# Segment placement in a gated cross-attention and expert kernel: steps moved behind their producers, dense products moved to other banks

**Profiler page.** How to read it: one execution, slowest core, us unless ns; L and a number is a source line. 1 busy time by engine, 2 the same in 40 slices (tenths; PEclk the granted TensorE clock), 3 DMA queues, 4 the chain that set the end, 5 groups by cost and what they waited for, 6 DMA issues and landing times. The chain is left out here.

```text
span 1428.7 us, 22889 instructions
## 1 busy us (share of the span) xinstructions
PE 1198.4 (84%) x6360; PEld 1012.3 (71%) x6360; DVE 1011.0 (71%) x5131; ACT 565.5 (40%) x1505; POOL 908.1 (64%) x876
## 2 busy tenths in 40 slices
PE   5678877987987788898887987997798798888899
PEld 3466766875776777676776876786687577676798
DVE  6878885677868666777775677777567786766643
ACT  1345444432433633333353433334443343363343
POOL 3776776576566747656664665747557655674774
PEclk9799998999998989899898998999899999998999
DMA  4332321232211123222122231212123222111321
GB/s 151 109 103 85 92 65 43 80 101 71 77 55 55 49 76 93 84 64 81 49 56 60 69 107 51 75 45 57 42 78 96 72 80 60 48 42 45 89 88 49
DMA packets 109727, 103.33 MB, mean 72 GB/s; under 512 B 46920, under 2 KB 83912, under 8 KB 109152
## 3 DMA queue, kind: packets, MB, share of 16 engines
q0 software_dynamic: 69120, 59.53, 15.5%
q1 hardware_dynamic: 40048, 42.21, 9.1%
q10 hardware_dynamic: 432, 0.14, 0.0%
HBM read 264.64 MB, written 4.19 MB: 188 GB/s over the span
## 5 line engine op out<-in xcount | busy, mean ns | idle before, releaser
L466 POOL DMA_INDIRECT rows<-in_table,idx x864 | 895.3, 1036 | 506.2 <-issue 319.9
L1121 PE MATMUL ps_g<-rows,diag 128*128 128x256 f32 x1728 | 467.7, 423 | 18.2 <-ACT diag L922 18.2
L922 ACT ACTIVATE diag<-consts_sb,w 128x128 f32<-128x128 f32 x891 | 283.4, 390 | 335.7 <-DVE w L730 331.6
L1121 PEld LDWEIGHTS ps_g<-rows,diag 128*128 128x128 f32 x1728 | 361.0, 214 | 77.3 <-ACT diag L922 21.4
L720 DVE CUSTOM_DVE_ANT_0 products<-h,rows 128x256 f32<-128x256 f32 x864 | 344.6, 416 | 8.2 <-PE ps_p L1062 2.1
L931 ACT ACTIVATE mlp_m<-ps_a 128x512 f32<-128x512 f32 x64 | 38.2, 597 | 206.4 <-PE ps_a L1099 206.4
L1099 PEld LDWEIGHTS ps_a<-ht_g,wg_sb 128*128 128x128 f32 x864 | 109.8, 200 | 4.9 <-ACT ht_d L903 2.0
L1087 PE MATMUL ps_sim<-wk_sb,ht_g 128*128 128x512 f32 x216 | 111.1, 641 | 1.0 <-ACT ht_g L898 1.0
L1099 PE MATMUL ps_a<-ht_g,wg_sb 128*128 128x128 f32 x864 | 110.7, 284 | 0.1
L1099 PE MATMUL ps_u<-ht_g,wu_sb 128*128 128x128 f32 x864 | 105.7, 276 | 0.0
L1107 PE MATMUL ps_g<-wd_sb,mlp_m 128*128 128x256 f32 x432 | 104.6, 385 | 0.0
(11 more groups left out here) (147 smaller groups left out, 1593.1 us busy)
## 6 DMA issues: line engine op xcount, KB each, us to landing
up_sb<-in_table SPq DMA_DIRECT2D x48, 512.0 KB
rows<-in_table,idx POOLq DMA_INDIRECT x864, 2.8
x_sb<-in_x SPq DMA_DIRECT2D x32, 128.0 KB, 2.2
ctx_sb<-in_ctx SPq DMA_DIRECT2D x32, 128.0 KB, 2.4
out_y<-o_sb SPq DMA_DIRECT2D x32, 128.0 KB, 1.7
wg_sb<-in_wg_t SPq DMA_DIRECT2D x1, 1024.0 KB, 8.1
wu_sb<-in_wu_t SPq DMA_DIRECT2D x1, 1024.0 KB, 10.1
wd_sb<-in_wd_t SPq DMA_DIRECT2D x1, 1024.0 KB, 12.0
```

What stands on the lines that cost most here:

```text
L466: pool.indirect_dma_start(rows[:, GS * (n % RING) + j, :], None, table, bass.IndirectOffsetOnAxis(ap=idx[:, c.i % 2, GS * g + j:GS * g + j ...
L922: made = act.activation(diag[:, n % DIAGS, j, :], ident, ACT.Copy, scale=w[:, c.i % 2, GS * g + j:GS * g + j + 1])
L1121: made = pe.matmul(ps_g[:, 0:D], diag[:, n % DIAGS, j, :], up, start=(s == 0), stop=(s == SLOTS))
```

**Starting point.**

| | before |
|---|---|
| time, median of 3 runs | 1435.07 us (1430.82 to 1437.81) |
| the profiled execution, its time | 1430.53 us |
| the profiled execution, its span | 1428.7 us |
| TensorE (PE) busy | 1198.4 us, 84% |
| VectorE (DVE) busy | 1011.0 us, 71% |
| GpSimd (POOL) busy | 908.1 us, 64% |
| ScalarE (ACT) busy | 565.5 us, 40% |
| granted TensorE clock, mean | 0.925 of full |

**Reference program.**

```python
def _L0_xattn_ref(inp_q, inp_k, inp_v, Wt, Wp, Wg, Wz, gamma, beta):      # 8 groups of 16 channels
    t = jnp.einsum('oc,bcd->bod', Wt, inp_v)
    p = jnp.einsum('oc,bcd->bod', Wp, inp_q)
    g = jnp.einsum('oc,bcd->bod', Wg, inp_k)
    ...
    att = jnp.einsum('bgcd,bgcd->bg', pg, gg) * SCALE
    x = att[:, :, None, None] * tg
    x = jnp.einsum('goc,bgcd->bgod', Wz, x)
    mean = x.mean(axis=(2, 3), keepdims=True)
    var = x.var(axis=(2, 3), keepdims=True)
    xn = (x - mean) / jnp.sqrt(var + EPS)
    xn = xn.reshape(b, C, d) * gamma[None, :, None] + beta[None, :, None]
    return xn + inp_v * RESID

def _L0_ffn_ref(hidden_states, Wq, keys, down_embed, up_embed, Wg, Wu, Wd):
    q = hidden_states @ Wq.T                                   # 2 x 4 heads x 64
    ...
    sim = jnp.einsum('pbthn,hkpn->pbthk', q, keys)             # 128 keys each
    sx, ix = jax.lax.top_k(sim[0], TOPK)                       # TOPK = 8
    sy, iy = jax.lax.top_k(sim[1], TOPK)
    ...
    scores, pk = jax.lax.top_k(all_scores, TOPK)
    indices = jnp.take_along_axis(all_indices, pk, axis=-1)
    down = down_embed[indices]                                 # tables of 4096 x 256
    up = up_embed[indices]
    w = jnp.einsum('btd,bthkd->bthk', hidden_states, down)
    w = jax.nn.silu(w) * jax.nn.softmax(scores, axis=-1)
    experts_states = jnp.einsum('bthk,bthkd->btd', w, up)
    mlp = jax.nn.silu(hidden_states @ Wg.T) * (hidden_states @ Wu.T) @ Wd.T
    return mlp + experts_states

x = x + jnp.tanh(g_xattn[0]) * _L0_xattn_ref(_layernorm(x), ctx, ctx, ...)      # x, ctx: 32 x 128 x 256 f32
x = x + jnp.tanh(g_ffn[0]) * _L0_ffn_ref(_layernorm(x), ...)
```

**Change tried.** Every step now stands one or more segments behind the step that makes its data. The attention parts of a tile (norm of x, products, sums, means, variance, affine, residual) are seven steps in seven consecutive segments from a `begin` given for each tile, instead of at fixed segments of a window with one or two tiles; the residual of a tile is done before its window of similarities begins. The transposition of h for gathered tiles goes through `ps_a` and no longer through `ps_p`. The dense tiles' spread and score products go through the two similarity banks `ps_sim` instead of `ps_a` and `ps_u`, and their MLP products come in their third and fourth window instead of the last one; the special tables for the last dense tile are gone, so that it ends in the last window. On TensorE the expert product of a segment comes near its beginning; on ScalarE the silu of the MLP comes ahead of the diagonals. `x1_g` has four buffers instead of three, and the diagonal of the last table row has a tile of its own.

```diff
-ONEHOT_AT = [(3, 2), (3, 2), (3, 4), (3, 4), (3, 5), (3, 5), (3, 6), (3, 6)]
-SPREAD_AT = [(3, 3), (3, 3), (3, 5), (3, 5), (3, 6), (3, 6), (3, 7), (3, 7)]
-SCORES_AT = [(3, 7), (4, 0), (4, 3), (4, 5), (5, 0), (5, 3), (6, 0), (6, 3)]
-SCALE_AT = [(4, 0), (4, 1), (4, 4), (4, 6), (5, 1), (5, 4), (6, 1), (6, 4)]
-RAISE_AT = [(4, 0), (4, 3), (4, 5), (5, 0), (5, 3), (5, 5), (6, 3), (6, 5)]
-MLP_AT = [(7, 0), (7, 3)]
-GATE_AT = [(7, 1), (7, 4)]
-DOWN_AT = [(7, 3), (7, 5)]
-FINISH_AT = (7, 6)
-
-LATE_SCORES_AT = [(3, 7), (4, 0), (4, 3), (4, 5), (5, 0), (5, 3), (5, 5), (5, 7)]
-LATE_SCALE_AT = [(4, 0), (4, 1), (4, 4), (4, 6), (5, 1), (5, 4), (5, 6), (6, 0)]
-LATE_RAISE_AT = [(4, 0), (4, 3), (4, 5), (5, 0), (5, 3), (5, 5), (5, 7), (6, 0)]
-LATE_MLP_AT = [(6, 1), (6, 3)]
-LATE_GATE_AT = [(6, 2), (6, 4)]
-LATE_DOWN_AT = [(6, 3), (6, 5)]
-LATE_FINISH_AT = (6, 6)
-
-TURN_TABLE_AT = [(0, 3), (0, 5), (0, 7), (1, 0), (1, 5), (1, 7), (2, 0), (2, 5)]
+ONEHOT_AT = [(2, 7), (2, 7), (3, 2), (3, 2), (3, 5), (3, 5), (3, 6), (3, 6)]
+SPREAD_AT = [(3, 0), (3, 0), (3, 4), (3, 4), (3, 6), (3, 6), (3, 7), (3, 7)]
+SCORES_AT = [(4, 0), (4, 4), (4, 6), (5, 0), (5, 4), (5, 6), (6, 0), (6, 4)]
+SCALE_AT = [(4, 1), (4, 6), (4, 7), (5, 1), (5, 6), (5, 7), (6, 1), (6, 6)]
+RAISE_AT = [(4, 2), (4, 7), (5, 2), (5, 2), (5, 7), (6, 2), (6, 2), (6, 7)]
+MLP_AT = [(2, 1), (2, 7)]
+GATE_AT = [(2, 3), (3, 0)]
+DOWN_AT = [(2, 4), (3, 2)]
+NORM_AT, TURN_AT, SIMS_AT, TOPS_AT, PAIRS_AT = (1, 3), (1, 4), (1, 5), (1, 6), (2, 1)
+PACK_AT, SHARES_AT, FIRST_AT, WIDEN_AT, FINISH_AT = (2, 3), (2, 5), (2, 6), [(2, 7), (3, 5)], (7, 1)
+
+TURN_TABLE_AT = [(0, 2), (0, 4), (0, 6), (1, 2), (1, 4), (1, 6), (2, 4), (2, 6)]
+
+NORM_X, PRODUCTS, SUMS, MEANS, VAR, AFFINE, RESIDUAL = range(7)
...
+    G, DT, by_at = [], [], []
+    for i in range(gathered_tiles):
+        v, k = divmod(i - 3, PERIOD)
+        if i == 3 or (k == 0 and i > 3):
+            if v < DENSE_TILES:
+                DT.append(Tile(True, v, len(by_at), 5 if v == 0 else GROUPS * PERIOD * v))
+                by_at.append(DT[-1])
+        begin = None if i < 2 else 0 if i == 2 else (10, 16, 22, 28, 34)[k] if v == 0 else GROUPS * PERIOD * v + (6, 12, 19, 26, 33)[k]
+        G.append(Tile(False, i, len(by_at), begin))
+        by_at.append(G[-1])
+        assert i < 2 or begin + RESIDUAL <= GROUPS * (i - 1)
+    assert len(DT) == DENSE_TILES and len(by_at) == B
 
...
+    def attending(win, seg):
+
+        for n in by_at[2:]:
+            if 0 <= GROUPS * win + seg - n.begin <= RESIDUAL:
+                yield n, GROUPS * win + seg - n.begin
+
...
         def bank_of(k):
-            return (ps_u, u_ready, u_taken, u_fill) if k % 2 else (ps_a, a_ready, a_taken, a_fill)
+            return ps_sim[k % 2], s_ready[k % 2], s_taken[k % 2], s_fill[k % 2]
 
...
-            def key_tops0(n):
-
-                dve.wait_ge(sims_ready, 2 * n.fr + 1)
+            def key_tops(n):
+
+                for f in range(2):
+                    dve.wait_ge(s_ready[f], s_fill[f]["sims", n.dense, n.i] + 1)
                 hold(dve, dve_held)
-                for ph in range(HEADS):
-                    dve.max(top_of[n.dense][:, ph, :], sim(ph))
-
-            def key_tops1(n):
-
-                dve.wait_ge(sims_ready, 2 * n.fr + 2)
-                hold(dve, dve_held)
-                for ph in range(HEADS, NH2):
+                for ph in range(NH2):
                     made = dve.max(top_of[n.dense][:, ph, :], sim(ph))
                 ffn_chain.did(made)
                 ffn_chain.settle_apart()
                 for ph in range(NH2):
                     made = dve.max_index(top_ix_of[n.dense][:, ph, :], top_of[n.dense][:, ph, :], sim(ph))
-                made.then_inc(sims_used, 1)
+                    if ph % HEADS == HEADS - 1:
+                        made.then_inc(s_taken[ph // HEADS], 1)
 
...
             def finish(n):
                 if n.dense:
-                    dve.wait_ge(m_used, gates[mlp_key(n, 1)] + 1)
+                    dve.wait_ge(raised, BLOCKS * (n.i + 1))
                 else:
                     dve.wait_ge(rows_used, GROUPS * (n.i + 1))
 
...
             def window(win):
-                c = G[win]
-                n = G[win + 1] if win + 1 < gathered_tiles else None
-                turns = attended(win)
-                m = turns[0] if turns else None
-                m2 = turns[1] if len(turns) > 1 else None
+                c = G[win] if win < windows else None
+                n = G[win + 1] if win + 1 < windows else None
                 dots_c = Dots(c)
                 for seg in range(GROUPS):
                     end = GS * (seg + 1)
+                    for n_, step in attending(win, seg):
+                        if step == RESIDUAL:
+                            residual(n_)
+                    if seg == 0 and n:
+                        norm_h(n)
+                    if seg == 2 and win > 0:
+                        finish(G[win - 1])
+                    if seg == 2 and n:
+                        key_tops(n)
+                    if seg == 3 and n:
+                        dots_c.beside(ffn_chain, pair_tops, n, end)
+                    if seg == 4 and n:
+                        dots_c.beside(ffn_chain, decode, n, end)
+                    if seg == 5 and n:
+                        dots_c.beside(ffn_chain, weights, n, end)
+                    for n_, step in attending(win, seg):
+                        if step == NORM_X:
+                            dots_c.beside(attn_chain, norm_x, n_, end)
+                        if step == SUMS:
+                            z_stats(n_)
+                            pg_sums(n_)
+                        if step == MEANS:
+                            dots_c.until(end - 2)
+                            spread_stats(n_)
+                        if step == AFFINE:
+                            dots_c.beside(attn_chain, affine, n_, end)
                     for d, here in under_way(win, seg):
-                        for k in steps(SCALE_AT, LATE_SCALE_AT, d, here):
+                        for k in steps(GATE_AT, here):
+                            mlp_gate(d, k)
+                        for k in steps(SCALE_AT, here):
                             scale(d, k)
-                        for k in steps(GATE_AT, LATE_GATE_AT, d, here):
-                            mlp_gate(d, k)
-                        if here == (LATE_FINISH_AT if late(d) else FINISH_AT):
+                        if here == NORM_AT:
+                            dots_c.beside(ffn_chain, norm_h, d, end)
+                        if here == TOPS_AT:
+                            key_tops(d)
+                        if here == PAIRS_AT:
+                            dots_c.beside(ffn_chain, pair_tops, d, end)
+                        if here == PACK_AT:
+                            dots_c.beside(ffn_chain, pack, d, end)
+                        if here == SHARES_AT:
+                            dots_c.beside(ffn_chain, turn_slots, d, end)
+                        if here == FIRST_AT:
+                            first_keys(d)
+                        for k in steps(ONEHOT_AT, here):
+                            second_keys(d, k)
+                        if here == FINISH_AT:
                             finish(d)
-                    if seg == 0:
-                        if n:
-                            residual(n)
-                            norm_h(n)
-                        if m:
-                            dots_c.beside(attn_chain, norm_x, m, end)
-                    if seg == 1 and n:
-                        key_tops0(n)
-                    if seg == 2:
-                        if n:
-                            key_tops1(n)
-                        if m:
-                            z_stats(m)
-                        if n:
-                            pair_tops(n)
-                        if win > 0:
-                            finish(G[win - 1])
-                    if seg == 3:
-                        if m:
-                            pg_sums(m)
-                            spread_stats(m)
-                        mlp_gate(c, 0)
-                        if n:
-                            dots_c.beside(ffn_chain, decode, n, end)
-                    if seg == 4 and m:
-                        dots_c.beside(attn_chain, affine, m, end)
-                    if seg == 5:
-                        mlp_gate(c, 1)
-                        if n:
-                            dots_c.beside(ffn_chain, weights, n, end)
-                        if m2:
-                            residual(m)
-                            dots_c.beside(attn_chain, norm_x, m2, end)
-                    if seg == 6 and m2:
-                        z_stats(m2)
-                    if seg == 7 and m2:
-                        pg_sums(m2)
-                        spread_stats(m2)
-                        dots_c.beside(attn_chain, affine, m2, end)
-                    for d, here in under_way(win, seg):
```

(264 more changed lines are left out.)

157 lines of the change are left out of this document (53 added, 104 removed).

**Forecast.** TensorE was taken as the bound, 1198.4 us busy of 1428.7. Saved waits of 130 us off 1435 gave 1305; 15 us for the near gather made 1320 us, between 1275 and 1390.

**Outcome.** Change in run time: -7.5%.

The changed kernel takes 1324.56 us (median of 9 runs, 1319.09 to 1329.85) against 1432.26 us (10 runs, 1429.34 to 1437.81) for the kernel before, measured beside it: ratio 0.9246, 95% interval 0.9228 to 0.9264. That is 108 us or 7.5% faster.

A forecast was written before the change was run, and what follows sets the result against it.

The forecast's parts named there:

- 130 us of saved waits: TensorE's idle time: 90 us at the transposition, 30 at the finish, 10 at diagonals and dense waits, taken off 1435 us.
- 15 us for the gather: Added to the time because TensorE and the gather, two engines so near each other, hinder each other.
- three hand-backs: TensorE waiting for the normed h (103.7 us), the finish of the tile before (63.2 us) and the diagonals (18.2 us).
- The wait for h: TensorE's transposition in segment 0 waits for the h VectorE norms in that segment: 90 of 103.7 us saved.
- The wait for the finish: A tile's first expert product waits for the finish of the tile before: perhaps 30 of 63.2 us saved.
- 10 us more for TensorE from the diagonals and the dense tiles' steps: Diagonals (18.2 us) and VectorE's dense waits for ScalarE (105.1 us on the scale step) give TensorE another 10 us.
- The clock "could give some of it back": A clock nearer 1.00 in a fuller TensorE, against 0.92 mid-run, could give back some of the 15 us; no size.
- The gather as the next limit: 864 gathers, 895.3 us busy plus 319.9 us of issue, with about 40 us ahead and 10 behind: floor about 1265 us.
- The way to the slower side: Silu ahead of diagonals, later decoding, last-window dense tile: 2 us each per window, longer tail, about 1460 us; slower 0.09.
- The 15 us feared for the last dense tile in the last window: Within the slower case: the tail at the kernel's end takes 15 us more.

The follow-up runs named there:

- the first filling: Kernel before, with 14 extra unread products ahead of each transposition of h that TensorE waits for: 1443.16 us against 1433.04, ratio 1.0063.

**Why the prediction was right in its number, and where its sum was not.**

The forecast was 1320 us, with a range of 1275 to 1390; measured were 1324.56 us. The main cause of the gain is that two hand-overs in each window no longer hold TensorE as long, that of h in the first segment and that of the finish in the third: it waited 103.7 us for the normed h before its transposition and 63.2 us for the finish of the last tile before its first expert product, and now waits 9.8 us and 19.9 us. The clock adds to it: with fewer long pauses TensorE does the same work in 47.2 us less. With the transposition alone put back to the head of the window in the changed kernel, the time rose to 1401.5 us, 77 us of the 108 that had been gained. With the finish alone moved to the end of its segment it rose to 1394.6 us, by 70 us. The two prices make 147 us, more than the whole gain, so neither is a share of it.

The number was met by luck. The prediction took 130 us of saved waits off and added 15 us for the gather, 115 us in all. The span fell by 104.4 us, but of that only 57.2 us are saved waits; 47.2 us came from the clock, which stood in the sum at nothing, and the 15 us for the gather do not show.

- *TensorE, busy for 1198.4 of 1428.7 us, bounds the kernel, and its idle time lies almost wholly in three hand-backs: right in the main.* Busy and idle time account for the whole span by definition, but the experiments show that TensorE's waits set the end: 68.6 us of waits, put back at the transposition, cost 77 us. The three named waits are 185 of the 230 us.
- *The wait for h, 90 of 103.7 us saved: right.* It was 93.9 us.
- *The wait for the finish, 30 of 63.2 us saved: a little low.* It was 43.3 us.
- *10 us more for TensorE from the diagonals and the dense tiles' steps: the failed term.* VectorE's wait in the scale step did fall, from 105.1 us to 18.2 us, but TensorE's waits in these places grew. Its wait for the diagonals went from 18.2 us to 54.0 us. It waited 26.9 us, where it had waited 0.4 us, for the bank `ps_u`, which is free only after VectorE's gate of the MLP product that lies in it (`mlp_m`): 11.6 us before transpositions of the table, and 15.3 us before gathered tiles' MLP products, of which four waits of 3.6 us stand behind a dense tile's MLP product that the change moved into that window. It waited 11.9 us (1.0 before) for the copy of the turned h, and 11.5 us for the similarity banks, which the dense products now share. One of the waits for `ps_u`:

```profile
654.57 3.55 PE L1044 MATMUL ps_u<-ht_g,wu_sb 128*128 128x128 f32 x16 [3.64 <-DVE mlp_m L720]
```

- *130 us of idle time saved in all: it was 57.2 us.* At the two hand-overs 137 us were taken away, and 80 us came back as other waits. The sum had no term for waits that come back.
- *The clock "could give some of it back": right in kind, and left without a size.* It was 47.2 us of TensorE's busy time, at a granted clock of 0.968 instead of 0.925, and this made up for most of the missing 73 us. The profile before had a bound for it, as an estimate: 0.925 for a span of 1428.7 us is 107 us of clock missing, in pauses and in work together. That the clock follows the pauses was shown by filling the pauses of the kernel before with useless products of 3.7 us each, in the same order of steps. TensorE's own work fell by 43 us and the kernel got 19 us faster (1433.8 to 1415.2), although the filling overran the shorter pauses by 20 us in all. By the Trainium skill ("TensorE: Matmul & The Clock Gate", part 1) an idle TensorE falls from 2.4 GHz to 1.2 GHz. The trace agrees, with 1.00 before a pause of 5.04 us and 0.50 for some 6 us behind it.
- *The gather as the next limit, with a floor of 1265 us, and 15 us for two engines so near each other: wrong.* With half of the gathers left out the kernel took 1323.4 us instead of 1324.6. GpSimd's work and issue, 1215 us before the change and 1168 us after it, are hidden behind a ring of six groups, and the issue time in that floor was no fixed price: it fell from 319.9 us to 266.3 us.
- *The way to the slower side, fixed orders that cost 2 us in each window (a silu ahead of the diagonals, decoding a segment later), and a longer tail: the right place to look, but the silu is not the step.* Some 80 us of new waits is 3 us in each of 27 windows. But the silu ahead of the diagonals is not the cause: at all 42 of TensorE's waits for diagonals ScalarE began them within 0.06 us of the end of VectorE's weights. VectorE was late. At 25 of the 42 (34.4 of 54.0 us) it had tops and indices of a tile in the 3 us ahead of the weights, at 9 (13.2 us) the one-hot keys of a dense tile. In one such place it waited 3.28 us for the similarities of a dense tile and then had their tops and indices (4 us, from 618.4) ahead of the dot that releases the weights, and TensorE stood for 2.50 us:

```profile
618.39 1.68 DVE L571 MAX8 top_d<-ps_sim 128x8 f32<-128x128 f32 x8 [3.28 <-PE ps_sim L1032]
...
622.15 0.29 DVE L575 FIND_INDEX8 top_ix_d<-top_d,ps_sim 128x8 uint16<-128x128 f32 x1
622.36 0.40 DVE L702 CUSTOM_DVE_ANT_0 products<-h,rows 128x256 f32<-128x256 f32 x1
622.68 0.16 DVE L712 TENSOR_TENSOR w<-silu,pv 128x4 f32<-128x4 f32 x1
```

```profile
624.21 2.00 PE L1068 MATMUL ps_g<-rows,diag 128*128 128x256 f32 x8 [2.50 <-ACT diag L885]
```

No run moved these steps, so what they cost in time is not shown. The 15 us feared for the last dense tile in the last window do not show: TensorE was idle for 6.2 of the last 44.3 us, against 3.0 of the last 49.0 us before.

The parts of the change do not add up one by one. With the expert product alone moved to the head of its segment, in the kernel before, the time rose to 1594 us: the product then waited 171.5 us for a finish that still stood behind VectorE's tops, and the attention product waited behind it. In the changed kernel the same order comes with the finish at the head and the readers of the attention product a segment later; which of the two it needs was not tried by itself. What the similarity banks give to the dense products by themselves (VectorE's wait in the scale step fell by 86.9 us, TensorE waits 11.5 us for the banks), and what the even pace of the attention parts gives, was not tried and stays open.

**What to carry to other kernels.**

In a schedule with fixed orders on several engines, look for the steps that stand first in their segment on one engine and are made in the same segment on another: here 78.4 us of pauses at one such step, instead of 9.8 us, cost 77 us. Check the maker before moving the reader: with the reader moved alone, ahead of a finish that was not ready, the kernel took 161 us more. When adding up, expect part of the removed waits to come back elsewhere (80 of 137 us here), and price the clock that comes with them from the same instructions at both levels (1.89 and 3.62 us here).

**What the runs showed of the hardware.**

- A pause of TensorE cost more than its own length: one of 5.04 us was followed by some 6 us at a granted clock of 0.50, in which eight records of the expert product took 3.62 us instead of 1.89. Behind a pause of 1.60 us, left of one that was filled, they took 1.89 us. In one profile of the kernel before, pauses of equal length ended differently: four of 2.88 us had 0.60, 0.60, 0.64 and 1.00 in the 1.5 us behind them.
- Useless products in a pause can make a kernel faster: 97.1 us of them, 3.7 us in each of 26 windows, brought 1433.8 us to 1415.2 us. 164.5 us of them, 6.3 us in pauses of 4.0 us in the mean, brought 1433.0 us to 1443.2 us.
- A matrix product of 128x256 in f32 shows as two records and takes 0.43 us at the full clock (8 records, four products, start 1.73 us before the next ones: 700.74 and 702.47 us, at 1.00). Fourteen of them had been taken for 3 us, half of that, and this mis-sized the first filling.
- Halving the indirect gathers, from 914.4 us to 467.9 us of GpSimd's busy time, left the time at 1323.4 us (1324.6 with all of them) and left the expert product at 390 ns.
